# Emitting the stages of a recurrent subtile interleaved with those of the next one

## The diff under test

`emit_rwkv` is cut into seven functions: `rA` (decay), `rB1` (five exponentials and products, and the gate exponential `pg`), `rB2` (q*k product, diagonal, scaled queries, transposed keys), `rC1` (scores and select), `rC2` (output matmuls and state update), `rD1` (group norm and gate), `rD2` (transposes, output projection, store). They are emitted so that parts of the next subtile of the same megatile stand between those of this one. The first subtile's A and B parts and the last one's D parts have nothing beside them. Waits are added where a tile is now written earlier than before, and the decay split waits for `gt` of the subtile before instead of `arg4`.

```diff
@@ state of the semaphores @@
-          "argA_free": 0, "argB_free": 0}
+          "argA_free": 0, "argB_free": 0, "fac_rd": 0, "z_rd_t": 0}
@@ in emit_megatile @@
+        rA(it, s, m, 0)
+        rB1(it, 0)
+        rB2(it, 0)
         for ts_ in range(NST):
-            emit_rwkv(it, s, m, ts_)
+            rC1(it, ts_)
+            if ts_ + 1 < NST:
+                rA(it, s, m, ts_ + 1)
+            rC2(it, ts_)
+            if ts_ + 1 < NST:
+                rB1(it, ts_ + 1)
+            rD1(it, ts_)
+            if ts_ + 1 < NST:
+                rB2(it, ts_ + 1)
+            rD2(it, s, m, ts_)
@@ decay, in rA @@
 def pw2_v(e, en, ts_=ts_):
     en.w(cs, ev[f"wexp{ts_}"])
     if ts_ > 0:
-        en.w(ct, ev[f"arg4_{ts_-1}"])
+        en.w(ct, ev[f"gt{ts_-1}"])
@@ products, in rB1 @@
 def parg_v(e, en, ai=ai, fac=fac, qk=qk, ts_=ts_):
     en.w(cs, ev[f"aexp{ai}_{ts_}"])
+    en.w(ct, st["fac_rd"])
@@ transposed keys, in rB2 @@
 def pkt_t(e, en, ts_=ts_):
     en.w(cv, ev[f"fac4_{ts_}"])
     en.w(cv, st["ptr_free"])
+    en.w(cv, st.get("mt_psum_rd", 0))
     en.w(cs, st["qk_free"])
@@ output matmuls and state update, in rC2 @@
 def po_t(e, en, ts_=ts_):
...
     en.w(cv, st.get("o_psum_rd", 0))
+    en.w(cv, st.get("sg_psum_rd", 0))
...
     st["ksT_rd"] = ev[f"ow{ts_}"]
+    st["fac_rd"] = ev[f"ow{ts_}"]
...
 def pov_v(e, en, ts_=ts_):
...
     en.w(cv, st.get("oz_rd", 0))
+    en.w(ct, st.get("z_rd_t", 0))
@@ transposes, in rD2 @@
     ev[f"ogt{ts_}"] = sig_t(e)
+    st["z_rd_t"] = ev[f"ogt{ts_}"]
```

More of the change, by code:

```diff
@@ L815, in emit_megatile, with rA @@
         st["vgo_rd"] = ev["sprj3"]
-    def emit_rwkv(it, s, m, ts_):
-        tok0 = m * T + ts_ * 128
+    def rA(it, s, m, ts_):
         def pw2_t(e, en, ts_=ts_):
@@ L853, in emit_rwkv, with rB1 @@
             dump(f"whi_{it}", sb_whi, cv, ev["wsp0"])
[L855 to L860, removed]
+    def rB1(it, ts_):
+        A5 = [("qe", sb_mqe, -1.0, sb_qe, sb_q), ("ke", sb_mke, 1.0, sb_ke, sb_k),
+              ("kw", sb_mkw, -1.0, sb_kw, sb_k), ("qt", sb_mqt, -1.0, sb_qt, sb_q),
+              ("ks", sb_mks, -1.0, sb_ks, sb_k)]
+        for ai, (anm, msk, scl, fac, qk) in enumerate(A5):
             bank = Pa if ai % 2 == 0 else Pb
@@ L900, in emit_rwkv @@
         if ts_ == 0:
[L901 to L907, removed]
+            dump(f"qe_{it}", sb_qe, cv, ev["fac0_0"])
+            dump(f"ke_{it}", sb_ke, cv, ev["fac1_0"])
+            dump(f"qt_{it}", sb_qt, cv, ev["fac3_0"])
+            dump(f"ks_{it}", sb_ks, cv, ev["fac4_0"])
         def pg_t(e, en, ts_=ts_):
@@ L924, in emit_rwkv, with rB2 @@
         on("scalar", pg_s)
+    def rB2(it, ts_):
         def pqk_v(e, en, ts_=ts_):
@@ L951, in emit_rwkv @@
         on("tensor", pdg_t)
-        if stop == "r_gd":
-            return
         def pqg_v(e, en, ts_=ts_):
@@ L985, in emit_rwkv, with rC1 @@
         on("vector", pkt_v)
-        if stop == "r_qg":
-            return
+    def rC1(it, ts_):
         def pmt_t(e, en, ts_=ts_):
             en.w(cv, ev[f"fac1_{ts_}"])
-            en.w(cv, ev[f"kw_{ts_}"] if False else ev[f"fac2_{ts_}"])
+            en.w(cv, ev[f"fac2_{ts_}"])
             en.w(cv, ev[f"qg{ts_}"])
@@ L1026, in emit_rwkv, with rC2 @@
             dump(f"mt_{it}", sb_mt, cv, ev["sel0"])
-        if stop == "r_mt":
-            return
+    def rC2(it, ts_):
         def po_t(e, en, ts_=ts_):
@@ L1083, in emit_rwkv, with rD1 @@
             dump(f"S_{it}", sb_S, cv, ev["osb0"])
-        if stop == "r_o":
-            return
+    def rD1(it, ts_):
         def pgn_s(e, en, ts_=ts_):
@@ L1141, in emit_rwkv, with rD2 @@
             dump(f"og_{it}", sb_z, cv, ev["ogv0"])
-        if stop == "r_gn":
-            return
+    def rD2(it, s, m, ts_):
+        tok0 = m * T + ts_ * 128
         def pot_t(e, en, ts_=ts_):
```

## What the kernel has to compute

```python
xn = layernorm(x)                                  # x [16, 2048, 1024]
x5 = tanh((xn + delta * x0_mu) @ x0_w.T)           # delta = token shift - xn
mix = einsum(x5, x2_w) + x_bias                    # five inputs r, w, k, v, g
r, k, v, g = (xn + delta * mix_i) @ {r,k,v,g}_w.T
w = -exp(tanh((xn + delta * w_mu) @ w_w1.T) @ w_w2.T + w_b2)
# per head (4 heads, DK 128, DV 256), chunked over tokens
wc = cumsum(w)
kw = k * exp(wc[-1] - wc); qe = q * exp(wc - w); ke = k * exp(-wc)
o = qe @ S + tril(qe @ ke.T, -1) @ v + (q * u * k).sum(-1) * v
S = S * exp(wc[-1]) + kw.T @ v                     # carried state
s = (groupnorm(o) * gn_w + gn_b) * silu(g) @ o_w.T
gff = silu((silu(xn @ wg.T) * (xn @ wu.T)) @ wd.T)
out = x + s * gff
```

## The kernel as it stood

| | before |
|---|---|
| median of 2 runs | 4624.07 us (4620.1 to 4628.04) |
| profiled execution, its own time | 4619.29 us |
| its span, first to last instruction, slowest core | 4617.8 us |
| PE busy | 2227.5 us (48%) |
| DVE busy | 1449.0 us (31%) |
| ACT busy | 1429.3 us (31%), 903.2 us of it 704 table loads |
| POOL busy | 303.8 us (7%) |
| granted TensorE clock, slowest core | 0.730 |

### Its profile

How to read it: one execution, slowest core, us unless ns; L and a number is a source line. 1 busy time by engine, 2 the same in 40 slices (tenths; PEclk the granted TensorE clock), 3 DMA queues, 4 the chain that set the end, 5 groups by cost and what they waited for, 6 DMA issues and landing times.

```text
span 4617.8 us, 36135 instructions; the slowest of 8 cores (4575.9 to 4617.8 us)
## 1 busy us (share of the span) xinstructions
PE 2227.5 (48%) x11424; PEld 993.5 (22%) x11424; DVE 1449.0 (31%) x2844; ACT 1429.3 (31%) x1584; POOL 303.8 (7%) x525
## 2 busy tenths in 40 slices
PE   0386224762257522675217742187323872248622
PEld 0132111321123211232113321032211321113211
DVE  0221442314432143322433124331343304422144
ACT  0342233332243222332233332243323423324222
POOL 1010000100011000100001000010000100001000
PEclk9998557975589755897559865598656985569755
DMA  9545004530144302442024420254103540034400
GB/s 156 100 73 91 6 9 85 87 70 10 33 77 81 57 10 46 73 80 49 10 55 81 72 44 10 50 90 75 33 10 68 83 91 5 10 73 76 89 10 10
DMA packets 88441, 257.77 MB, mean 56 GB/s; under 512 B 10206, under 2 KB 10527, under 8 KB 84639
## 3 DMA queue, kind: packets, MB, share of 16 engines
q0 software_dynamic: 83088, 221.82, 28.6%
q1 hardware_dynamic: 5168, 33.62, 3.3%
HBM read 443.65 MB, written 33.55 MB: 103 GB/s over the span
## 4 chain that ended last, share of the span: by engine, by line
DVE 20%; PEldq 19%; issue 17%; DMA 14%; ACT 11%; PEld 8%; ACTq 5%; another core or an unknown queue 3%; DVEq 2%; POOL 1%; POOLq 0%; SPq 0%
PEldq L285 18%; ACT L146 11%; DMA sb_fu<-w_fu 7%; ACTq L151 5%; DVE sb_qg L146 5%; DMA sb_x<-x 4%; DMA sb_vgo<-w_g 2%; DVE sb_z L146 2%; DVE sb_gst L146 2%; DVE sb_S L146 2%; DVE sb_o L146 2%; DVE sb_xin L146 1%; DVEq L144 1%; PEld Po L740 1%
## 5 line engine op out<-in xcount | busy, mean ns | idle before, releaser
L146 ACT ACT_TABLE_LOAD x704 | 903.2, 1283 | 3149.8 <-PEq L285 1831.7
L1149 PE MATMUL PtrT<-sb_id,sb_z 128*128 128x128 bf16 x256 | 32.4, 306 | 611.9 <-DVEq L151 611.9
L407 PE MATMUL PtrT<-sb_id,sb_xnt 128*128 128x128 bf16 x256 | 32.4, 306 | 513.4 <-DVEq L151 372.5
L146 DVE COPY sb_gff<-PtrT 128x512 bf16<-128x512 bf16 x64 | 27.2, 425 | 744.2 <-PEq L285 744.2
L577 PE MATMUL Pa<-sb_xnT,sb_fg 128*128 128x512 bf16 x768 | 191.4, 394 | 68.7 <-DMA sb_fu<-w_fu 38.3
L577 PE MATMUL Psm<-sb_xnT,sb_fg 128*128 128x512 bf16 x768 | 182.4, 380 | 67.9 <-DMA sb_fu<-w_fu 50.6
L459 PE MATMUL Pb<-sb_hall,sb_fd 128*128 128x512 bf16 x768 | 202.6, 428 | 7.5 <-issue 7.5
L146 DVE TENSOR_SCALAR sb_qg<-sb_qe,sb_G 128x32 bf16<-128x32 bf16 x768 | 179.9, 234 | 83.5 <-PEq L285 21.9
L557 POOL DMA_DIRECT2D sb_fg<-w_fg x192 | 108.8, 567 | 1435.1 <-PEq L285 1395.8
L1170 PE MATMUL Po<-sb_vgo,sb_ogT 128*128 128x512 bf16 x512 | 183.1, 536 | 32.6 <-DVEq L151 32.6
L146 DVE SCALAR_TENSOR_TENSOR sb_hall<-Pb,sb_scr 128x512 bf16<-128x512 f32 x96 | 66.4, 692 | 419.6 <-ACTq L151 414.6
(11 more groups left out here) (162 smaller groups left out, 3546.4 us busy)
## 6 DMA issues: line engine op xcount, KB each, us to landing
sb_fg<-w_fg POOLq DMA_DIRECT2D x192, 256.0 KB, 4.0
sb_fu<-w_fu POOLq DMA_DIRECT2D x192, 256.0 KB, 4.7
sb_fd<-w_fd POOLq DMA_DIRECT2D x64, 768.0 KB, 7.9
sb_x<-x SPq DMA_DIRECT2D x32, 512.0 KB, 3.5
sb_vgo<-w_v POOLq DMA_DIRECT2D x8, 2048.0 KB, 19.0
sb_vgo<-w_g POOLq DMA_DIRECT2D x8, 2048.0 KB, 16.3
sb_vgo<-w_o POOLq DMA_DIRECT2D x8, 2048.0 KB, 17.0
out<-sb_sg POOLq DMA_DIRECT2D x32, 512.0 KB, 5.6
```

The costliest lines, as they stand in the source:

```text
L146: return fn(*a, **k)
L407: e.transpose(Ptr[:, c * 128:(c + 1) * 128], sb_xnt[:, 0, c * 128:(c + 1) * 128], sb_id[:])
L1149: e.transpose(Ptr[:, c * 128:(c + 1) * 128], sb_z[:, c * 128:(c + 1) * 128], sb_id[:])
```

## Measured

New time over old: 0.9596, so faster.

The kernel takes 4439.9 us, the median of 11 runs (4429.55 to 4539.15). The ratio to the kernel before, in undisturbed runs, is 0.9596, with a 95% interval from 0.9568 to 0.9625: about 187 us less. In some runs of either kernel one die has a lower granted clock; they are left out of every ratio here, so ratios are compared and not medians. The forecast of 4466 us (4415 to 4515) held the time.

A forecast was written before the change was run, and what follows sets the result against it. No engine was taken to bound the recurrent subtiles, only a serial chain of waits; 8.5 us hidden less 2.0 of new waits gives 6.5 us, times 24 is 156 us, so 4466 us, range 4415 to 4515.

The forecast's parts named there:

- one serial chain: 32 recurrent subtiles: no engine bounds them, a chain of waits hops between TensorE, ScalarE and VectorE, 58.1 us each.
- decay and two exponentials: In 24 of 32 subtiles, the next one's decay and first two factor exponentials get hidden, 8.5 us per overlapped subtile.
- The room beside the state update: Output matmuls and state update: VectorE's update part lasts 1163.61 to 1170.10, matmuls another 3 us, enough for the early pieces.
- the third would wait for the first product on VectorE: VectorE works in order, so the third exponential waits for state update and first factor product; nothing more hides.
- The reverse case: Early exponentials don't hide, output matmuls held back; only 2 us of new waits remain, 24 times, about 4672 us; slower: 0.02.
- The new waits: Three waits added per overlapped subtile, 2.0 us in sum, taken off the 8.5 us hidden.
- 0.6 for the first product: The first factor product now comes between state update and third exponential, about 0.6 us.
- 0.8 for the gate exponential: Group norm's Square sits behind the gate exponential, 1.5 us with table load; 0.8 charged, q*k product covered most before.
- 0.6 for the output product and scores before the select: The 1.23 us output product now precedes the mask select, and score matmuls come only after the projection: 0.6 us net.
- The two charges of 0.6: New waits per overlapped subtile: first factor product before third exponential; output product and scores before select; 0.6 us each.
- the forecast's 6.5: Net gain per overlapped subtile: 8.5 us hidden less 2.0 us of new waits; times 24 is 156 us.
- the stages between the recurrences stay as they are: The feed-forward and projection stages, outside the recurrent subtiles, were expected not to change.

## Looking back

### Why the prediction was right

**The main cause.** The kernel's recurrent subtiles are one serial chain, and the change takes the next subtile's decay and two exponentials out of it. Three measurements show it. The distance between two masked selects, one per subtile, fell from 58.1 to 51.1 us in the 24 overlapped subtiles, 24 times 7.0 or 169 us of the 187 measured, while the busy time of VectorE and ScalarE changed by at most 1 us each. TensorE executes the same matmuls, some of them faster (below). With the next subtile's decay alone emitted early, the ratio to the kernel before was 0.9853 (0.9797 to 0.9908) and the period 54.5 us, 3.6 less, for a stretch that measures 3.8 in the trace of before. With the five exponentials early too, but the scaled queries and transposed keys back behind the store, it was 0.9710 (0.9681 to 0.9740) and 52.5 us. The whole change has 0.9596 (0.9568 to 0.9625).

**The room beside the state update.** The prediction said that decay and two exponentials, 8.5 us, would fit beside the output matmuls and the state update, and that the third would wait for the first product on VectorE. It did: the second exponential ends at 1073.51 and the update at 1075.81, and the third one's table load begins 0.11 us after the first product ends. The reverse case, that these pieces hold back the output matmuls and only new waits remain (about 4672 us), did not come: the decay split ends at 1068.70, and VectorE takes up the output 0.27 us later.

**The new waits.** They were put at 2.0 us per overlapped subtile: 0.6 for the first product, 0.8 for the gate exponential, 0.6 for the output product and scores before the select. Read in one subtile of each trace, the hidden part is 8.8 us (from the projection's end at 1132.33 to the third exponential's table load at 1141.12 before; 8.5 in the forecast). The first product costs 0.72 (from the update's end to the third exponential's table load after). The select starts 1.61 us after the projection, where a round trip of the scores took 0.94 before, so the output product costs 0.67.

The sum can be checked on the pieces of the chain that moved, in the mean over the overlapped subtiles of all eight cores. From the end of the state update to the statistics it took 2.58 us before and 11.04 after, where the forecast's terms give 11.0 (2.6, 0.6 for the product, 6.3 for three exponentials, 1.5 for the gate exponential). From the start of the output product to the next select it took 27.08 us before and 1.41 after, while 10.69 us of that work, the diagonal term, the scaled queries and the transposed keys, moved in ahead of the projection. Together 8.46 - 25.67 + 10.69, that is 6.5 us less, the forecast's 6.5. With the measured terms above this leaves about 0.9 us for the gate exponential, charged 0.8 since before the change the q*k product covered most of it. Moving the gate exponential behind the group norm's square root took 1.64 us off the wait for the statistics, 1.4 off the period, and brought the ratio to 0.9519 (0.9493 to 0.9545), so this wait is real. The two charges of 0.6 have no run of their own.

**What was off.** 6.5 us per overlapped subtile were forecast and 7.0 measured. The missing term is TensorE's clock in the output and state matmuls, which the sum priced as before. They took 2.72 us at granted clock 0.50 (1.2 GHz). In 22 of the 24 overlapped places on the slowest core they now take 1.47 us at 1.00 (2.4 GHz), because they begin 2.9 us after the projection's end, and not 28 us after it with TensorE mostly idle. The Trainium skill, page "TensorE: Matmul & The Clock Gate", section on the HAM clock gate, says that the array's clock has these two levels and follows how busy the engine has been; the trace agrees. Over the 32 subtiles they went from 139.4 to 97.5 us of busy time. Not all of the 1.25 us reaches the chain, since VectorE takes up the output only after the decay split: from the select's first copy to the update's end it takes 10.0 us in the mean instead of 10.6. That is 0.6 us, and with the other pieces' 6.5 it makes the 7.1 that the eight cores show in the mean (58.2 to 51.1). With the scaled queries and transposed keys back behind the store, where the matmuls lie 14 us from the projection, all of them took 2.72 us again and that same stretch 10.7 us. With the work in its old order and 16 added matmuls ahead of the scores, the period fell by 0.6 us as well, but the time's ratio was 0.9994 (0.9956 to 1.0033), so the share of the clock is read from the traces and not from an end time.

**What stays open.** 187 us less 24 times 7.0 leaves about 18 us. The forecast said that the stages between the recurrences stay as they are. The stretch from the last select of a megatile to the first of the next, on cores 0 to 3, took 382.8 us before and 380.4 after, some 17 us over 7 such stretches; about 1.2 of the 2.4 us lie in the last subtile's output matmuls and projection. On cores 4 to 7 it is not shorter (382.3 and 383.7, at a granted clock of 0.730 and 0.745), and single cores differ by 5 us and more, so this part is not shown. The ratio's interval is 26 us wide. Also not known is why, with the gate exponential moved, fewer bursts got the higher clock at the same distance, and why the first of VectorE's four products of the diagonal term is followed by a gap of about 0.4 us in some subtiles after.

### What to carry to other kernels

Where no engine is busy for more than half of a stretch, write down the chain of one iteration and ask which pieces of the next one need nothing from this one's end; moving exactly these beside a long piece on other engines is worth their length less the new waits, and a partial move is worth its part (3.8 us of chain gave 3.6). Then walk each in-order queue for what now stands in front of the old chain: one 1.5 us exponential ahead of the Square cost 0.8% of the whole kernel. Look also at how far each burst of matmuls lies from the last long one: the same 12 matmuls took 2.72 us at distances of 14, 24 and 28 us, and 1.47 us at 2.9 in most places. Don't count on the near distance alone, since with one exponential moved a third to a half of them were slow at 2.9 as well.

### What the runs showed of the hardware

- TensorE's granted clock rises in the course of a 16-matmul burst of 128x512 (mean 0.62 over the projection before, 0.63 after) and is still 1.00 in 22 of 24 bursts of output matmuls that begin 2.9 us behind it on core 7 of the kernel after. With the gate exponential moved, only 12 of 24 (core 4) were that fast at the same distance, and at 14, 24 and 28 us none on the cores read. With 16 added matmuls ahead of the scores it fell in places from 1.00 to 0.50 in the middle of the output matmuls, so the added matmuls helped only in part.
- In this kernel ScalarE loads a table ahead of nearly every activation group, also between two exponentials: 704 loads of 1283 ns, 903.2 us, 63% of its busy time. The Trainium skill, page "ScalarE: Activation LUTs", section on what ACT_TABLE_LOAD costs, gives about 1283 ns for one; the trace agrees. The load is why a 0.20 us gate exponential is a 1.5 us wait.
